# Fused attention and mixture-of-experts block: fewer zero products, the last expert pair in its own banks, new instruction orders, and a first small transfer on ScalarE's queue

**Profile.** The page is one execution under the profiler, slowest core; times in us unless marked ns, Lnnn a source line. Parts: engine busy times, 40 slices in busy tenths (PEclk is TensorE's granted clock), DMA queues, the critical chain, the costliest instruction groups (busy, mean ns, idle before and its releaser), DMA issues.

```text
span 102.6 us, 2603 instructions; the slowest of 8 cores (100.3 to 102.6 us)
## 1 busy us (share of the span) xinstructions
PE 93.6 (91%) x752; PEld 84.7 (83%) x752; DVE 72.4 (71%) x132; ACT 62.6 (61%) x109; POOL 47.8 (47%) x52
## 2 busy tenths in 40 slices
PE   0999999598999999997999999998999999999930
PEld 0999999498998999996999997784999999569930
DVE  4533999999997989984989493955299989510420
ACT  5007879759693329759906679447997898641100
POOL 5126899002899995917794222007969000040000
PEclk9999999999999999999999999999999999999995
DMA  1889999200537697930760000199000000000002
GB/s 31 110 283 372 303 310 291 99 3 0 199 63 184 165 272 232 229 103 0 224 188 0 6 0 0 14 256 220 31 0 0 0 6 0 0 0 6 0 12 94
DMA packets 6349, 11.05 MB, mean 108 GB/s; under 512 B 704, under 2 KB 1344, under 8 KB 6336
## 3 DMA queue, kind: packets, MB, share of 16 engines
q1 hardware_dynamic: 6336, 10.88, 37.9%
HBM read 10.62 MB, written 0.26 MB: 106 GB/s over the span
## 4 chain that ended last, share of the span: by engine, by line
PE 63%; DVE 9%; DMA 9%; issue 9%; ACT 5%; DVEq 1%; ACTq 0%; SPq 0%
PE ffn L640 24%; PE acc L615 13%; DMA raw<-experts 9%; PE ring L737 7%; PE ring L746 6%; PE acc L652 6%; PE ring L756 4%; DVE e_lo L278 3%; PE ring L726 2%; DVE sg L588 1%; ACT e_hi L392 1%; ACT th L460 1%; ACT probs L448 1%; DVE kz L473 1%; PE ring L765 1%
## 5 line engine op out<-in xcount | busy, mean ns | idle before, releaser
L278 POOL TENSOR_TENSOR e_lo<-raw,e_hi 128x512 fp32r<-128x512 f32 x16 | 20.6, 1304 | 22.2 <-ACT e_hi L392 22.2
L392 ACT ACTIVATE e_hi<-raw 128x512 fp32r<-128x512 f32 x36 | 21.7, 627 | 5.3 <-DMA raw<-experts 4.2
L564 DVE TENSOR_REDUCE qa<-ring 128x2 fp32r<-128x1024 f32 x16 | 19.4, 1223 | 6.7 <-PE ring L737 6.5
L448 ACT ACTIVATE probs<-ring 128x1024 f32<-128x1024 f32 x16 | 16.3, 1025 | 7.0 <-PE ring L746 6.7
L640 PE MATMUL ffn<-x_hi,e_hi 128*128 128x256 f32 x96 | 19.4, 283 | 0.0
L640 PE MATMUL ffn<-x_hi,e_lo 128*128 128x256 f32 x96 | 19.2, 281 | 0.0
L640 PE MATMUL ffn<-x_lo,e_hi 128*128 128x256 f32 x96 | 19.2, 281 | 0.0
L278 DVE TENSOR_TENSOR e_lo<-raw,e_hi 128x512 fp32r<-128x512 f32 x20 | 16.6, 838 | 2.3 <-ACT e_hi L392 2.3
L640 PEld LDWEIGHTS ffn<-x_hi,e_hi 128*128 128x128 f32 x96 | 15.8, 188 | 1.5 <-issue 0.2
L640 PEld LDWEIGHTS ffn<-x_lo,e_hi 128*128 128x128 f32 x96 | 14.7, 188 | 0.0
L640 PEld LDWEIGHTS ffn<-x_hi,e_lo 128*128 128x128 f32 x96 | 14.7, 188 | 0.0
(11 more groups left out here) (102 smaller groups left out, 139.9 us busy)
## 6 DMA issues: line engine op xcount, KB each, us to landing
raw<-experts SPq DMA_DIRECT2D x36, 256.0 KB, 4.8
w_raw<-w_proj SPq DMA_DIRECT2D x1, 320.0 KB, 5.6
xs<-x SPq DMA_DIRECT2D x2, 128.0 KB, 2.4
xs<-x SPq DMA_DIRECT2D x1, 256.0 KB, 6.6
wo_raw<-w_out SPq DMA_DIRECT2D x1, 256.0 KB, 4.5
out<-xs SPq DMA_DIRECT2D x2, 128.0 KB, 2.1
cs<-cos_sin SPq DMA_DIRECT2D x1, 64.0 KB, 6.9
```

The lines of the kernel that those rows point to most:

```text
L278: on.tensor_tensor(e_lo[:, k % SLOTS, :], raw[:, k % RAWS, :], e_hi[:, k % SLOTS, :].bitcast(F32), ALU.subtract).then_inc(done, 1)
L392: nc.scalar.activation(e_hi[:, k % SLOTS, :], raw[:, k % RAWS, :], ACT.Copy).then_inc(hi_done, 1)
L448: nc.scalar.activation(to, slot(("sT", q, n))[:], ACT.Exp, scale=SCALE).then_inc(ring_by_act, 1)
L564: nc.vector.tensor_reduce(qa[:, b, head:head + 2, M_AT].bitcast(F32R), scores, AX.X, ALU.max, negate=True).then_inc(ring_by_dve, 1)
```

**Starting point.**

| | before |
|---|---|
| time, median of 3 runs | 104.28 us (104.15 to 113.04) |
| the profiled execution's own time | 104.34 us |
| its span, slowest core | 102.6 us (cores: 100.3 to 102.6) |
| TensorE (PE) busy | 93.6 us, 91% |
| VectorE (DVE) busy | 72.4 us, 71% |
| ScalarE (ACT) busy | 62.6 us, 61% |
| GpSimd (POOL) busy | 47.8 us, 47% |
| zero products, line 652 | 38, busy 7.8 us |
| load of `w_proj`, 320 KB | 5.6 us from issue to landing |
| loads of `experts`, 36 of 256 KB | 4.8 us from issue to landing |

**Task.**

```python
def attn(x, w_attn, w_out):              # 16 query heads of 16, one key head, one value head
    qkv = x @ w_attn
    ...
    q = q * cos + _rotate_half(q) * sin
    k = k * cos + _rotate_half(k) * sin
    scores = jnp.matmul(q, jnp.swapaxes(k, -1, -2)) * hd ** (-0.5)
    out = jnp.matmul(jax.nn.softmax(scores, axis=-1), v)
    ...
    return out @ w_out

def ffn(h, gate_kernel, gate_proj, up_proj, down_proj):   # 32 experts of width 96, the best 8 of a token
    weights, selected = jax.lax.top_k(softmax(h @ gate_kernel), 8)
    weights = weights / jnp.sum(weights, axis=-1, keepdims=True)
    ...
    expert_out = (silu(h @ gate_proj[e]) * (h @ up_proj[e])) @ down_proj[e]
    ...                                  # summed over the chosen experts with their weights

xn = _layernorm(x, axis=-1)              # x is (4, 512, 256), float32
x = x + attn(xn, w_attn, w_out) + ffn(xn, gate_kernel, gate_proj, up_proj, down_proj)
```

**Change tried.**

1. The zero products number 26 (14, 6, 3, 3) where there were 38 (18, 10, 5, 5). They read a tile `zeros` of their own, 128 by 256, which VectorE clears first; before they read `kz`, 128 by 1024. Three of the four groups stand ahead of the first transpose, where two stood.
2. The last pair's down product (`down` 22 and 23 before) is `down_last`. It follows the last output projection, and writes each half of the tokens to a bank of its own that the gate and up products had used. VectorE adds `acc` to the input in a step `sum`, and then each half of the last pair.
3. ScalarE's first instruction is a transfer of 16 rows of 64 bytes, 1 KB, of `w_proj` into a tile that nothing reads.
4. The lists of all engines are in a new order: the load of piece 0 follows that of the other half of the sequence, for example, and the output projection's weights are loaded next to last. The numbers of products, copies and subtractions of the experts and of the attention stay as they were.

The diff, with most of the lists cut:

```diff
-WARM = (18, 10, 5, 5)
+WARM = (14, 6, 3, 3)
...
+DMAS = 16
...
-    "sp": [("x", 0), ("x", 1), ("w",), ("load", 0), ("x_other",), ("load", 4), ("load", 1), ("load", 3), ("cs",),
...
+    "sp": [("x", 0), ("x", 1), ("w",), ("x_other",), ("load", 0), ("load", 3), ("load", 1), ("load", 7), ("cs",),
+           ("load", 9), ("load", 2), ("load", 4), ("load", 6), ("load", 5), ("load", 10), ("load", 8), ("load", 15),
+           ("load", 12), ("load", 11), ("load", 13), ("load", 16), ("load", 14), ("load", 18), ("load", 22), ("load", 25),
+           ("load", 24), ("load", 19), ("load", 17), ("load", 27), ("load", 23), ("load", 26), ("load", 21), ("load", 28),
...
+           ("load", 29), ("load", 30), ("load", 20), ("load", 31), ("load", 32), ("load", 33), ("load", 34), ("wo",),
            ("load", 35)],
...
-    "pe": [("warm", 0), ("warm", 1), ("xT", 0), ("warm", 2), ("xT", 1), ("warm", 3), ("proj", 0), ("proj", 1),
-           ("gate", 0), ("up", 0), ("xT_other",), ("gate", 1), ("kvo",), ("up", 1), ("wq",), ("T1", 0), ("gate", 2),
-           ("up", 2), ("kT",), ("T1", 1), ("down", 0), ("down", 1), ("S", 0, 0), ("gate", 3), ("S", 0, 3), ("up", 3),
...
-           ("sT", 3, 2), ("up", 11), ("sT", 2, 3), ("down", 16), ("sT", 3, 3), ("down", 17), ("PV", 2), ("oT", 0),
-           ("down", 18), ("PV", 3), ("out", 0), ("down", 19), ("turn", 1), ("down", 20), ("down", 21), ("oT", 1),
-           ("down", 22), ("down", 23), ("out", 1)],
+    "pe": [("warm", 0), ("warm", 1), ("warm", 2), ("xT", 0), ("warm", 3), ("xT", 1), ("proj", 0), ("proj", 1),
+           ("gate", 0), ("xT_other",), ("up", 0), ("kvo",), ("gate", 1), ("T1", 0), ("up", 1), ("wq",), ("gate", 2),
...
+           ("down", 15), ("sT", 3, 2), ("up", 11), ("sT", 3, 1), ("down", 16), ("PV", 2), ("PV", 3), ("out", 0),
+           ("down", 17), ("turn", 1), ("down", 18), ("down", 19), ("oT", 1), ("down", 20), ("down", 21), ("out", 1),
+           ("down_last",)],
...
-           ("tanh", 11), ("exp", 3, 2), ("hi", 35), ("exp", 2, 3), ("exp", 3, 3), ("h_hi", 10), ("pvs", 2), ("o_hi", 0),
-           ("h_hi", 11), ("pvs", 3), ("o_hi", 1)],
...
+           ("tanh", 11), ("exp", 3, 1), ("h_hi", 9), ("pvs", 2), ("h_hi", 10), ("hi", 35), ("hi", 32), ("pvs", 3),
+           ("h_hi", 11), ("o_hi", 1)],
...
-           ("lo", 35), ("hid", 11), ("h_lo", 10), ("o_lo", 0), ("o_tok", 1), ("o_lo", 1)],
...
+           ("o_tok", 1), ("lo", 35), ("o_lo", 1), ("h_lo", 11), ("sum",)],
...
+           ("h_lo", 9), ("h_lo", 10)],
...
+LAST = NPAIR - 1
...
+        touch = sb("touch", [DMAS, DMAS])
...
+        zeros = sb("zeros", [P, TOK], F32R)
...
+        def last_bank(b):
+            return ffn[(2 * NPAIR + b) % FBANKS][:, 0:D]
...
+            sp.wait_ge(touch_in, 16)
...
+            nc.scalar.dma_start(touch[:], w_proj[0:DMAS, 0, 0:DMAS]).then_inc(touch_in, 16)
...
+            nc.vector.memset(zeros[:].bitcast(F32), 0.0).then_inc(zero_done, 1)
             nc.vector.memset(kz[:].bitcast(F32), 0.0).then_inc(zero_done, 1)
             nc.vector.memset(wgt[:], 0.0).then_inc(zero_done, 1)
             for name, *at in STEPS["dve"]:
@@ -520,7 +533,7 @@
                     nc.vector.reciprocal(nrec[:], nsum[:]).then_inc(nrec_done, 1)
                     dve.wait_ge(nrec_done, 1)
                     dve.wait_ge(sel_done, 1)
-                    dve.wait_ge(zero_done, 2)
+                    dve.wait_ge(zero_done, 3)
                     for b in range(OB):
 
                         columns = wgt[:, b, :].rearrange("p (i n) -> p i n", i=GE // 2)[:, :, 0:2 * NG]
@@ -598,10 +611,14 @@
                     weigh(dve, nc.vector, at[0], hid_by_dve)
                 elif name == "h_lo":
                     split_hidden(dve, nc.vector, at[0], hlo_by_dve)
-
-            dve.wait_ge(acc_done, len(INTO_ACC))
+                elif name == "sum":
+                    dve.wait_ge(acc_done, len(INTO_ACC))
+                    nc.vector.tensor_tensor(flat(xs[:, 0:OB, :]), acc[:], flat(xs[:, 0:OB, :]), ALU.add).then_inc(sum_done, 1)
+
+            dve.wait_ge(sum_done, 1)
             for b in range(OB):
-                nc.vector.tensor_tensor(xs[:, b, :], acc[:, b * D:(b + 1) * D], xs[:, b, :], ALU.add).then_inc(result_done, 1)
+                dve.wait_ge(last_full, b + 1)
+                nc.vector.tensor_tensor(xs[:, b, :], last_bank(b), xs[:, b, :], ALU.add).then_inc(result_done, 1)
 
         @block.tensor
         def _(pe):
@@ -646,10 +663,10 @@
                 if name == "warm":
                     if at[0] == 0:
                         pe.wait_ge(zero_done, 1)
-                    else:
+                    elif at[0] == 1:
                         pe.wait_ge(own_in[0], 16)
                     for _ in range(WARM[at[0]]):
-                        pe.matmul(acc[:, 0:TOK], kz[:, 0, 0:P], kz[:, 1, 0:TOK], start=True, stop=True)
+                        pe.matmul(acc[:, 0:TOK], zeros[:, 0:P], zeros[:], start=True, stop=True)
                 elif name == "xT":
                     b = at[0]
                     dst = fill(step) if b == 0 else slot(("xT", 0))
@@ -784,6 +801,21 @@
                     j = at[0]
                     wait_if(pe, sg_done, j)
                     project(j, UP, up_full)
+                elif name == "down_last":
+                    k = 3 * LAST + DOWN
+                    pe.wait_ge(gu_done, LAST)
+                    pe.wait_ge(sg_done, NPAIR)
+                    pe.wait_ge(*lo_semaphore(k))
+                    pe.wait_ge(hhi_done, NPAIR)
+                    for b in range(OB):
+                        own = slice(b * P, (b + 1) * P)
+                        for part, (half, weights) in enumerate(((h_hi, e_hi), (h_hi, e_lo), (h_lo, e_hi))):
+                            if part == 2:
+                                pe.wait_ge(*hlo_semaphore(LAST))
+                            for i in range(2):
+                                mm = pe.matmul(last_bank(b), half[:, LAST % HBUF, i, own], piece(weights, k)[:, i, :],
+                                               start=part == 0 and i == 0, stop=part == 2 and i == 1)
+                        mm.then_inc(last_full, 1)
                 elif name == "down":
                     i = at[0]
                     j, k = i // 2, 3 * (i // 2) + DOWN
```

More of the change, by code:

```diff
@@ L55 @@
 STEPS = {
-    "sp": [("x", 0), ("x", 1), ("w",), ("load", 0), ("x_other",), ("load", 4), ("load", 1), ("load", 3), ("cs",),
[L57 to L60, removed]
-           ("load", 35)],
@@ L62 @@
-    "pe": [("warm", 0), ("warm", 1), ("xT", 0), ("warm", 2), ("xT", 1), ("warm", 3), ("proj", 0), ("proj", 1),
-           ("gate", 0), ("up", 0), ("xT_other",), ("gate", 1), ("kvo",), ("up", 1), ("wq",), ("T1", 0), ("gate", 2),
[10 rows of a table removed]
-           ("down", 18), ("PV", 3), ("out", 0), ("down", 19), ("turn", 1), ("down", 20), ("down", 21), ("oT", 1),
-           ("down", 22), ("down", 23), ("out", 1)],
-    "act": [("w_hi",), ("x_hi", 0), ("hi", 0), ("x_hi", 1), ("hi", 4), ("hi", 1), ("take", "proj", 0), ("take", "proj", 1),
-           ("hi", 7), ("hi", 3), ("router_exp", 0), ("tanh", 0), ("router_exp", 1), ("x_other",), ("hi", 2), ("q_hi", 0),
[4 rows of a table removed]
[L82 to L87, removed]
-           ("tanh", 11), ("exp", 3, 2), ("hi", 35), ("exp", 2, 3), ("exp", 3, 3), ("h_hi", 10), ("pvs", 2), ("o_hi", 0),
-           ("h_hi", 11), ("pvs", 3), ("o_hi", 1)],
@@ L103 @@
[L103 to L107, removed]
+    "sp": [("x", 0), ("x", 1), ("w",), ("x_other",), ("load", 0), ("load", 3), ("load", 1), ("load", 7), ("cs",),
[3 more added lines that the diff above has]
+           ("load", 29), ("load", 30), ("load", 20), ("load", 31), ("load", 32), ("load", 33), ("load", 34), ("wo",),
+           ("load", 35)],
@@ new lines @@
+    "pe": [("warm", 0), ("warm", 1), ("warm", 2), ("xT", 0), ("warm", 3), ("xT", 1), ("proj", 0), ("proj", 1),
+           ("gate", 0), ("xT_other",), ("up", 0), ("kvo",), ("gate", 1), ("T1", 0), ("up", 1), ("wq",), ("gate", 2),
[10 rows of a table added]
+           ("down", 17), ("turn", 1), ("down", 18), ("down", 19), ("oT", 1), ("down", 20), ("down", 21), ("out", 1),
+           ("down_last",)],
+    "act": [("w_hi",), ("x_hi", 0), ("x_hi", 1), ("hi", 0), ("hi", 3), ("hi", 1), ("take", "proj", 0), ("take", "proj", 1),
+           ("hi", 7), ("tanh", 0), ("router_exp", 0), ("router_exp", 1), ("x_other",), ("hi", 9), ("q_hi", 0), ("hi", 4),
+           ("take", "kvo"), ("hi", 2), ("hi", 6), ("tanh", 1), ("hi", 10), ("take", "wq"), ("take", "T1", 0), ("q_hi", 1),
+           ("tanh", 2), ("take", "kT"), ("take", "T1", 1), ("hi", 5), ("h_hi", 0), ("hi", 8), ("hi", 12), ("hi", 13),
+           ("tanh", 3), ("hi", 15), ("hi", 11), ("tanh", 4), ("hi", 16), ("hi", 14), ("take", "Tm", 0), ("h_hi", 1),
+           ("exp", 0, 0), ("take", "T1", 2), ("h_hi", 2), ("hi", 18), ("exp", 0, 1), ("tanh", 5), ("hi", 25), ("hi", 19),
```

(29 more changed lines are left out.)

**Effect.** The edit cost 2.4% of the run time.

The changed kernel takes 107.31 us (median of 6 runs, 106.47 to 107.81), the kernel before 104.56 us (6 runs). The ratio is 1.0242, with a 95% interval of 1.0204 to 1.028: slower by 2.4%. It was forecast to be faster. Medians are of all executions, ratios and intervals of those in the faster of two states that a program on all eight cores shows. The profile shown of the changed kernel is of its longest execution, 107.81 us.

The account below looks back on a forecast made before the run. TensorE was taken to bound the kernel almost from end to end, busy 93.60 of 102.60 us. The sum was 104.28 - 1.0 (start) - 0.38 (end) - 0.3 (gaps) = 102.6 us, range 101.2 to 104.2 us.

Parts of the forecast that it names:

- the start: Before the first projection product: fewer zero products let the projection start at 9.17 us or earlier instead of 10.05; 1.0 us off.
- the end: After the last product: one addition follows where two took 0.76 us; 0.38 us off.
- the stretch between first and last product: Same number of real products, so only gaps closed by the new orders shrink it; 0.3 of 2.45 us off.
- the rival that the new orders make VectorE late for TensorE: VectorE or ScalarE late, or loads late: gaps grow 2 us, 104.9 us; within 2% had 0.61, over 2% slower 0.03.
- The transfer: ScalarE's small first transfer: costs an issue while it waits for data, may help or hinder the weights' load; given nothing.

**Why the prediction was wrong.**

The forecast was 102.6 us, made of 1.0 us off at the start, 0.38 off at the end and 0.3 off in the gaps between; measured were 107.31.

**Main cause.** The new instruction lists alone made the kernel before 1.9% slower (ratio 1.0188, interval 1.0124 to 1.0252). In them GpSimd subtracts three pieces in a row while VectorE works through the router and the key, and VectorE's instructions with both inputs in SBUF waited for GpSimd's to end: 1.77 us instead of 0.68 and 1.30 instead of 0.21, on a path that TensorE waits for. With the same lists and GpSimd held back until that chain was done, the ratio was 0.9898 (0.9859 to 0.9936). So the collision is worth 2.9% (1.0188 less 0.9898, measured on two chips, each against the kernel before; by the two intervals 2 to 4%), about 3 us of 105, and accounts for the lists' whole loss; on the mean of the cores the last product came 2.17 us earlier.

**A second cause, the rest of the change.** The changed kernel with the old lists, that is with the fewer zero products, the transfer and the last pair in its own banks, was 1.6% slower than the kernel before (1.016, 1.0096 to 1.0224). So 1.9 and 1.6 don't add up to 2.4: in the changed kernel, going back to the old lists takes off only 0.8 point (1.0242 less 1.016). The losses overlap, and how is not taken apart. In that run the loss lies with the clock: on the four cores whose TensorE clock fell to half speed at 10 to 11 us the second transpose of the queries came at 27.04 us, on the four others at 24.93, and at 24.70 in the kernel before.

**The step that failed: the stretch between first and last product.** The prediction said that as the same number of real products is issued, this stretch "shrinks only by gaps that the new orders close". It grew from 88.07 to 91.72 us (mean of the cores, first projection product to the end of the last product). The forecast gave the new lists only a gain, 0.3 us, and let no instruction get longer by what its neighbours do. Yet before the change GpSimd stood idle exactly while VectorE's critical chain ran, from 17.9 to 24.95 us. The new lists filled that idle time. The prediction did name the rival that the new orders make VectorE late for TensorE, but gave it 2 us and a time of 104.9 us, and slower by over 2% got 3 chances in 100. That was the wrong weight, since the diff rewrote every list and I priced none of them.

The Trainium skill, page SBUF — State Buffer, section Who interferes with whom, says that a VectorE instruction with two SBUF inputs contends with a GpSimd instruction that reads SBUF, that the ports the two share are an exclusive lock, and that a VectorE instruction with at most one SBUF input, outside the modes that use both ports, doesn't contend. This case's traces agree: at 16.57 us a gating product (`gu`), which reads one input from PSUM, takes 0.68 us beside GpSimd's subtraction, while VectorE's subtraction and the router's product (`sel`), with two SBUF inputs, take 1.77 and 1.30. By that rule the lists could have been judged before the run, by asking what GpSimd does during each VectorE instruction that TensorE needs.

**The start.** The sum took 1.0 us off for it. The first projection product did come earlier, but by 0.58 us on the mean of the cores, and this did not reach the end. With the new zero products alone it came 1.30 us earlier, the second transpose of the queries 0.41 us later, and the kernel was 0.6% slower. On one core of that run TensorE waited 0.72 us for the copy of the second block of tokens, 0.69 for the rest of a piece and 0.97 for the router's weights: it only came to its waits sooner. I had taken an earlier start for an earlier end.

**The clock.** The prediction has no term for it. Where TensorE ran out of zero products and waited, or waited at 16 to 22 us, six of eight cores fell to the 1.2 GHz level for 3.4 to 6.8 us; at half speed a stretch of 3.4 us loses at most 1.7 us of work. In the kernel before, no core fell until its last product was done. The two cores of the changed kernel that didn't fall ended their last product 2.0 us later than the mean before, the six others 3.4 us later. With 38 zero products in the changed kernel one core fell, and it still took 106.44 us (1.0144), so with the new lists the clock adds to a loss that is there without it.

**The transfer: nothing.** The 1 KB transfer by itself made the kernel before 0.6% slower (1.0064), about 0.7 us, and the changed kernel without it had a ratio of 1.0114 instead of 1.0242. The sum had zero for it. How it costs time is not shown.

**The end.** The sum took 0.38 us off for it. The direction was right, the size 0.23: from last product to the end of the last addition 0.87 us became 0.64. In the changed kernel the addition of `acc` ends at 101.54 us and the next one starts at 102.06, so the first half's addition didn't get ahead of the last product, which starts at 101.77. With the old lists and the last pair's products behind the output projection, TensorE also waited 0.6 us for a copy that nothing covered any more.

**What stays open.** From the second transpose of the queries to the last product the new lists alone take 73.97 us, the old 73.01 (means of the cores), and this 1 us stays when GpSimd is held back at the router and the key. The traces point to the same collision: near 40 and 50 us TensorE waits 0.7 and 0.3 us for VectorE on every core of the changed kernel, each time behind a VectorE instruction that took 1.8 us instead of 0.68 beside a GpSimd subtraction, and the kernel before has neither wait. No run held GpSimd back there, so this is not shown. Nor is it shown why the second block of tokens is late on some cores in every kernel but the profiled run before. The changed kernel itself, with GpSimd held until the key's parts are done, was not run.

**What to carry to other kernels.**

When a change reorders lists, look at the neighbours: for each VectorE instruction on the path, see what GpSimd runs at that time, since two SBUF inputs there can more than double a time or make a 0.2 us instruction last 1.3. GpSimd's idle time can be what keeps VectorE fast, and holding GpSimd back with a wait can pay: it took these lists from 1.0188 to 0.9898. An earlier start counts only if the engine that sets the next wait also starts earlier. And before filler is taken away from TensorE, look for the waits behind it: here its clock fell on six cores, and it was full on all eight before.

**What the runs showed of the hardware.**

- A VectorE instruction that is held up ends after GpSimd's: on core 5 of the changed kernel GpSimd's three subtractions start at 16.32, 17.57 and 18.86 us, and VectorE's, begun at 17.68, ends at 19.45, 0.6 us after 18.86, nearly its own length. The third GpSimd one then takes 1.73 us where such a one takes 1.28, and `sel` ends at 20.67, 0.08 after it. The two engines took turns.
- The normalisation on VectorE, which has a single tensor input in SBUF, also took 1.72 us instead of 0.41 beside GpSimd's `w_lo` (core 3, 8.73 us).
- A transfer of 1 KB on a second queue, which nobody waits for until the end, cost 0.6%. The first block of tokens was taken up at 3.89 to 4.04 us (means of five kernels with it), and at 3.61 to 3.85 us (five without).
- TensorE's clock also had a granted value of 0.81, on four cores of the kernel before with the transfer, between 15 and 32 us; it is neither of the two levels. The kernel before, without the transfer, had mean clocks of 0.96 to 0.97 on some cores in most of its runs on the same chip, so the transfer need not be the reason.
